# One pool of seven PSUM banks, with new step orders in the first, middle and last batches, in an attention and mixture-of-experts kernel

### What does this kernel compute?

```python
x = L0_attn_x                                   # (16, 1024, 256), 16 heads of 16
q, k, v = split(x @ W_qkv); q, k = rope(q), rope(k)
att = causal_mask(einsum('bhtd,bhsd->bhts', q, k) / sqrt(16))
y = einsum('bhts,bhsd->bhtd', softmax(att), v).reshape(B, T, d) @ W_o
x = layernorm(x + y)
gate = softmax(x @ Wg + bg)                     # 8 experts, the top 2 kept, then normalized
y = einsum('bsi,eoi->bseo', x, We) + be         # all experts computed
x = layernorm(x + einsum('bso: sum over e of gate_sparse * y'))
```

### What was edited?

The three `ST` banks and the four shared banks become one pool of seven. The bank of each step no longer comes from turn-taking but is written behind it in the table ("/3"); only the part before the first table still takes turns. A step of TensorE now waits for the step that used its bank last, of either kind. The tables of the early stage, the first batch, the middle batches and the last batch have new orders; the table of the end has its steps listed with banks. The work of the steps is the same. Two stretches of the middle table stand below in both versions; the other tables are rewritten in the same manner.

```diff
-NB = 4
-NS = 3
+NB = 7
...
+    return [(kind, *map(int, place)) for kind, *place in (word.partition("/")[0].split(".") for word in table.split())]
+
+
+def placed(table):
+
+    words = (word.partition("/") for word in table.split())
+    return dict(zip(steps(table), (int(b) if b else None for _, _, b in words)))
+
...
-MIDDLE = steps("""
...
-ST.14.0 ST.14.1 B.1.4.0 B.1.4.1 YT.0.1 MOE.0.0.1 MASK.12 ST.14.2 ST.14.3 B.0.10.0 B.0.10.1 PV.12 MASK.13
-ST.15.0 ST.15.1 B.0.10.2 B.0.10.3 PV.13 ST.15.2 ST.15.3 B.0.11.0 B.0.11.1 MOE.0.0.2 MASK.15 B.0.11.2 B.0.11.3
-  MASK.14
-ST.16.0 ST.16.1 MOE.0.0.3 MC.0 ST.16.2 ST.16.3 B.1.4.2 B.1.4.3 PV.14 PV.15
-ST.17.0 ST.17.1 MT.0 MOE.0.1.0 B.1.5.0 B.1.5.1 ST.17.2 ST.17.3 YE.1.0 MOE.0.1.1 B.2.0.0 B.2.0.1
-ST.18.0 ST.18.1 MOE.0.1.2 ST.18.2 ST.18.3 B.2.0.2 B.2.0.3 PV.16 B.2.1.0 B.2.1.1 R1.1
-ST.19.0 ST.19.1 B.2.1.2 B.2.1.3 PV.17 ST.19.2 ST.19.3 ROPE.1.1 B.1.5.2 B.1.5.3 MOE.0.1.3 B.1.6.0 B.1.6.1
-ST.20.0 ST.20.1 PV.18 CAST.1.0 B.1.6.2 B.1.6.3 ST.20.2 ST.20.3 MOE.0.2.0
-ST.21.0 ST.21.1 B.1.7.0 B.1.7.1 PV.19 ST.21.2 ST.21.3 B.1.7.2 B.1.7.3 MOE.0.2.1
...
-ST.34.0 ST.34.1 MASK.33 GT.1 ST.34.2 ST.34.3 B.2.7.0 B.2.7.1 PV.33 BE.1.1 BE.1.0 MOE.1.0.0
-ST.35.0 ST.35.1 B.2.7.2 B.2.7.3 MOE.1.0.1 MOE.1.0.2 B.3.3.0 B.3.3.1 MASK.34 ST.35.2 ST.35.3 MASK.35 MOE.1.0.3
-  ROPE.1.3 MOE.1.1.0
-ST.36.0 ST.36.1 B.2.8.0 B.2.8.1 MOE.1.1.1 ST.36.2 ST.36.3 B.2.8.2 B.2.8.3 PV.34
-ST.37.0 ST.37.1 B.2.9.0 B.2.9.1 PV.35 YE.2.1 B.3.3.2 B.3.3.3 N2.0 ST.37.2 ST.37.3 MASK.37 MOE.1.1.2 MOE.1.1.3
-  VP.0 MASK.36 CAST.1.2
...
+MIDDLE_TABLE = """
...
+ST.12.0/2 ST.12.1/6 MASK.11 PV.10 PV.11 GB.0 ST.12.2/3 ST.12.3/4
+ST.13.0/2 ST.13.1/0 VCOPY.3 B.0.11.0/1 B.0.11.1/5 WO.1.0/6 B.0.11.2/3 B.0.11.3/4 ST.13.2/1 ST.13.3/0 GT.0/2
+  WO.1.1/5 MASK.12 MASK.13 MC.0 BE.0.0/6 BE.0.1/1 MOE.0.0.0/0 MOE.0.0.1/2 YE.0.1 MOE.0.0.2/3 MOE.0.0.3/4 R1.1
+  MT.0/5 MOE.0.1.0/6 MOE.0.1.1/1 N1A.1 MOE.0.1.2/0
+ST.14.0/2 ST.14.1/3 ST.14.2/4 ST.14.3/5 B.1.6.2/6 B.1.6.3/1 PV.12 PV.13
+ST.15.0/2 ST.15.1/3 ST.15.2/0 ST.15.3/4 MASK.14 B.2.0.0/5 B.2.0.1/6 MASK.15 YT.0.1/1
+ST.16.0/2 ST.16.1/3 B.2.0.2/5 B.2.0.3/0 B.2.1.0/6 B.2.1.1/4 PV.14 PV.15 ST.16.2/1 ST.16.3/2 ROPE.1.0 B.1.7.0/0
+  B.1.7.1/5
+ST.17.0/3 ST.17.1/6 MOE.0.1.3/4 B.1.7.2/1 B.1.7.3/2 B.1.8.0/5 B.1.8.1/3 MOE.0.2.0/6 ROPE.1.1 MOE.0.2.1/0 YE.1.0
+  ST.17.2/4 ST.17.3/1 B.1.8.2/2 B.1.8.3/5 MOE.0.2.2/3 MOE.0.2.3/6
+ST.18.0/4 ST.18.1/1 ST.18.2/0 ST.18.3/2 B.1.9.0/5 B.1.9.1/3 PV.16 B.2.1.2/4 B.2.1.3/6
+ST.19.0/1 ST.19.1/5 B.1.9.2/3 B.1.9.3/0 PV.17 B.2.2.0/2 B.2.2.1/4 ST.19.2/6 ST.19.3/1 B.1.10.0/3 B.1.10.1/5
+  CAST.1.0 MOE.0.3.0/0
+ST.20.0/2 ST.20.1/6 B.2.2.2/4 B.2.2.3/1 ST.20.2/3 ST.20.3/5 PV.18 B.2.3.0/2 B.2.3.1/0
+ST.21.0/6 ST.21.1/4 PV.19 B.2.3.2/3 B.2.3.3/1 B.2.4.0/5 B.2.4.1/6 ST.21.2/2 ST.21.3/4 MOE.0.3.1/0 MOE.0.3.2/3
+  MOE.0.3.3/2 MASK.20
...
+ST.32.0/6 ST.32.1/4 B.3.3.0/3 B.3.3.1/5 ROPE.1.2 PV.31 B.2.6.0/1 B.2.6.1/0 B.3.3.2/2 B.3.3.3/6 ST.32.2/3
+  ST.32.3/4 MOE.1.0.1/5 MOE.1.0.2/3
+ST.33.0/1 ST.33.1/4 ST.33.2/0 ST.33.3/2 MOE.1.0.3/6 ROPE.1.3 MOE.1.1.0/5 MOE.1.1.1/1 MOE.1.1.2/4 MOE.1.1.3/0
+  MOE.1.2.0/3
+ST.34.0/2 ST.34.1/0 MASK.32 ST.34.2/5 ST.34.3/4 B.3.4.0/1 B.3.4.1/6 PV.32
+ST.35.0/2 ST.35.1/0 B.3.4.2/3 B.3.4.3/5 ST.35.2/4 ST.35.3/1 MASK.33 PV.33 MASK.34
+ST.36.0/2 ST.36.1/6 B.2.6.2/0 B.2.6.3/1 MASK.35 ST.36.2/4 ST.36.3/3 MASK.36 N2A.0 PV.34 PV.35 B.3.5.0/0
+  B.3.5.1/2 B.3.5.2/5 B.3.5.3/6 MOE.1.2.1/1 MOE.1.2.2/4
...
+TABLES = {"early": EARLY_TABLE, "first": FIRST_TABLE, "mid": MIDDLE_TABLE, "last": LAST_TABLE, "post": POST_TABLE}
+ORDERS = {seg: steps(table) for seg, table in TABLES.items()}
+PLACED = {seg: placed(table) for seg, table in TABLES.items()}
@@ -329,8 +375,8 @@
 
     out = {}
     for seg in SEGMENTS:
-        for n, step in enumerate(s for s in plan(seg) if s[0] in BANKED):
-            out[seg, step] = n % NB
+        for n, step in enumerate(step for step in plan(seg) if step[0] in ("ST", *BANKED)):
+            out[seg, step] = PLACED[seg][step] if seg in PLACED else n % NB
     return out
 
 
@@ -355,6 +401,8 @@
                     add(name, seg, step)
             if step[0] in BANKED:
                 add(f"bank{bank(seg, step)}", seg, step)
+            if step[0] in ("ST", *BANKED):
+                add(f"users{bank(seg, step)}", seg, step)
             if step[0] == "LOAD":
                 add(f"stack{stack_of(seg, step)}", seg, step)
             if step[0] == "MT":
@@ -437,6 +485,20 @@
     return Count(seg, NMID - 1 if seg == "mid" else None)
 
 
+def user_before(c, step):
+
+    users = f"users{bank(c.seg, step)}"
+    here = BOOK[users, c.seg]
+    n = here.index(step)
+    while n == 0:
+        if c.seg == "pre":
+            return None, None
+        c = earlier(c)
+        here = BOOK.get((users, c.seg), [])
+        n = len(here)
+    return c, here[n - 1]
+
+
 def latest(c, step):
 
     while step not in plan(c.seg):
@@ -515,7 +577,6 @@
         gates = picked
         gates_parts = sb("gates_parts", [P, 4, NR], F32R)
 
-        st = [ctx.enter_context(nc.psum_tensor(f"scores{i}", [P, CH], F32)) for i in range(NS)]
         pv = ctx.enter_context(nc.psum_tensor("attend", [P, CH], F32))
         bk = [ctx.enter_context(nc.psum_tensor(f"bank{i}", [P, CH], F32)) for i in range(NB)]
 
@@ -784,7 +845,7 @@
                             done(act, c, "attended", ("PV", n - NW))
                         elif c.seg not in START:
                             act.wait_ge(S["attended"], c.from_start("attended", n))
-                    act.activation(weights[:, n % NW, hh, c0:CH], st[(QUAD * n + hh) % NS][:, c0:CH], ACT.Exp,
+                    act.activation(weights[:, n % NW, hh, c0:CH], bk[bank(c.seg, step)][:, c0:CH], ACT.Exp,
                                    scale=DH ** -0.5).then_inc(S["weights_ready"], 1)
                 elif kind == "YE":
                     s, qc = a
@@ -1071,14 +1132,17 @@
 
             def work(c, batch, kind, *a):
                 step = (kind, *a)
-                if kind in BANKED:
+                if kind in ("ST", *BANKED):
                     nb = bank(c.seg, step)
                     b, fu = bk[nb], full[nb]
 
                 def room():
 
-                    if c.seg != "pre" or BOOK[f"bank{nb}", "pre"].index(step) > 0:
-                        pe.wait_ge(free[nb], c.below(f"bank{nb}", step, 1))
+                    then, user = user_before(c, step)
+                    if user and user[0] == "ST":
+                        pe.wait_ge(S["weights_ready"], then.at("weights_ready", user))
+                    elif user:
+                        pe.wait_ge(free[nb], then.at(f"bank{nb}", user))
 
                 if kind == "END" and c.seg == "pre":
                     pe.wait_ge(S["const_v"], CONST_V)
@@ -1137,9 +1201,8 @@
                     c0 = score_width(kb, qc)
                     if it == 0 and hh == 0:
                         pe.wait_ge(S[f"maxrow{s}"], c.so_far(f"maxrow{s}", step, ROW_LOADS))
-                    if c.seg not in START or QUAD * n + hh >= NS:
-                        pe.wait_ge(S["weights_ready"], c.below("weights_ready", step, NS))
-                    pe.matmul(st[(QUAD * n + hh) % NS][:, c0:CH], pair(k_stack, MROWS, s, hh, slice(kb * P, (kb + 1) * P)),
+                    room()
+                    pe.matmul(b[:, c0:CH], pair(k_stack, MROWS, s, hh, slice(kb * P, (kb + 1) * P)),
                               pair(q_stack, MROWS, s, hh, slice(qc * CH + c0, (qc + 1) * CH)), start=True, stop=True) \
                         .then_inc(S["scores_ready"], 1)
                 elif kind == "PV":
```

More of the change, by code:

```diff
@@ L97, in steps @@
 def steps(table):
[L99 to L120, removed]
@@ L181 @@
[L181 to L187, removed]
@@ L221 @@
-ST.43.0 ST.43.1 B.2.11.2 B.2.11.3 PV.41 B.3.7.2 B.3.7.3 ST.43.2 ST.43.3 MC.2 MOE.1.3.3
-ST.44.0 ST.44.1 LOAD.3 B.3.8.0 B.3.8.1 VP.1 N2.1 B.3.8.2 B.3.8.3 ST.44.2 ST.44.3 PV.42 B.3.9.0 B.3.9.1
-ST.45.0 ST.45.1 R2.1 MT.2 VP.2 ST.45.2 ST.45.3 MASK.45 N2A.1 B.3.9.2 B.3.9.3 PV.43 B.3.10.0 B.3.10.1 MASK.44
-ST.46.0 ST.46.1 YT.3.0 VP.3 B.3.10.2 B.3.10.3 ST.46.2 ST.46.3 PV.44 B.3.11.0 B.3.11.1 MASK.46
-ST.47.0 ST.47.1 B.3.11.2 B.3.11.3 ST.47.2 ST.47.3 MASK.47 PV.45
-""")
-LAST = steps("""
-ST.0.0 ST.0.1 B.0.0.0 B.0.0.1 PV.46 PV.47 B.0.0.2 B.0.0.3 YE.3.1 ST.0.2 ST.0.3 B.0.1.0 B.0.1.1 B.0.1.2 B.0.1.3
@@ L272 @@
-ST.42.0 ST.42.1 N2A.0 MOE.1.3.0 ST.42.2 ST.42.3 MOE.1.3.1 MOE.1.3.2
-ST.43.0 ST.43.1 PV.41 ST.43.2 ST.43.3 MOE.1.3.3
-ST.44.0 ST.44.1 N2.1 ST.44.2 ST.44.3 PV.42
-ST.45.0 ST.45.1 R2.1 ST.45.2 ST.45.3 MASK.45 N2A.1 PV.43 MASK.44
-ST.46.0 ST.46.1 YT.3.0 ST.46.2 ST.46.3 PV.44 MASK.46
-ST.47.0 ST.47.1 ST.47.2 ST.47.3 MASK.47 PV.45
-""")
-POST = steps("""
-PV.46 PV.47 YE.3.1 XR.0 XR.1 YT.3.1 HT.0.0 HT.0.1 WO.0.0 WO.0.1 HT.1.0 HT.1.1 R1.0 N1A.0 WO.1.0 WO.1.1 ZT.0.0
-  ZT.0.1 R1.1 GL.0 N1A.1 GLT.0 GA.0 GB.0 GT.0 BE.0.0 BE.0.1 MOE.0.0.0 MOE.0.0.1 MOE.0.0.2 MOE.0.0.3 MOE.0.1.0
-  MOE.0.1.1 MOE.0.1.2 MOE.0.1.3 MOE.0.2.0 MOE.0.2.1 MOE.0.2.2 MOE.0.2.3 MOE.0.3.0 MOE.0.3.1 MOE.0.3.2 MOE.0.3.3
```

(103 more changed lines are left out.)

219 lines of the change are left out of this document (101 added, 118 removed).

### Where does the old version spend its time?

How to read it: one execution, slowest core, us unless ns; L and a number is a source line. 1 busy time by engine, 2 the same in 40 slices (tenths; PEclk the granted TensorE clock), 3 DMA queues, 4 the chain that set the end, 5 groups by cost and what they waited for, 6 DMA issues and landing times.

```text
span 3111.8 us, 58478 instructions
## 1 busy us (share of the span) xinstructions
PE 2962.5 (95%) x18752; PEld 1400.9 (45%) x18752; DVE 2656.9 (85%) x8449; ACT 1812.8 (58%) x4125; POOL 1053.1 (34%) x1295
## 2 busy tenths in 40 slices
...
DMA packets 136930, 143.84 MB, mean 46 GB/s; under 512 B 29080, under 2 KB 111280, under 8 KB 136368
## 3 DMA queue, kind: packets, MB, share of 16 engines
...
## 4 chain that ended last, share of the span: by engine, by line
PE 79%; DVE 13%; issue 4%; DMA 1%; ACT 1%; POOL 0%; SPq 0%; DVEq 0%; ACTq 0%; POOLq 0%
PE bank L1068 26%; PE attend L1164 16%; PE bank L1125 10%; PE scores L1142 9%; PE bank L1105 6%; PE bank L1114 4%; DVE maxima L919 3%; PE bank L1188 3%; DVE bank L916 3%; PE bank L1172 2%; PE bank L1093 1%; DMA x_in<-in_x 1%; PE bank L1179 1%; PE bank L1196 1%; PE bank L1228 1%
## 5 line engine op out<-in xcount | busy, mean ns | idle before, releaser
L787 ACT ACTIVATE weights<-scores 128x512 f32<-128x512 f32 (+3 forms) x3072 | 1330.8, 492 | 836.2 <-PE scores L1142 828.5
L916 DVE CUSTOM_DVE_ANT_0 bank<-bank,far_q 128x128 f32<-128x128 f32 (+3 forms) x2048 | 956.2, 516 | 147.3 <-PE bank L1125 136.2
L919 DVE TENSOR_REDUCE maxima<-bank 128x1 f32<-128x512 f32 x1024 | 646.7, 682 | 50.1 <-PE bank L1125 47.7
L1164 PE MATMUL attend<-weights,values 128*32 128x512 f32 (+3 forms) x6144 | 655.4, 513 | 0.0
L1125 PE MATMUL bank<-k_stack,q_stack 48*128 48x512 f16 (+3 forms) x3072 | 581.2, 340 | 44.3 <-DVE maxima_hi L916 16.8
L706 POOL TENSOR_SCALAR_AFFINE_SELECT weights<-weights 128x512 f32<-128x512 f32 x512 | 320.8, 636 | 883.8 <-ACT weights L787 883.8
L1142 PE MATMUL scores<-q_stack,k_stack 51*128 51x512 f16 (+3 forms) x3072 | 564.2, 337 | 20.9 <-ACT weights L787 10.7
L1125 PEld LDWEIGHTS bank<-k_stack,q_stack 48*128 48x128 f16 x3072 | 174.4, 95 | 478.3 <-issue 315.3
L1142 PEld LDWEIGHTS scores<-q_stack,k_stack 51*128 51x128 f16 x3072 | 169.8, 94 | 448.9 <-ACT weights L787 256.5
L1068 PE MATMUL bank<-wexp_hi,zT_hi 128*128 128x512 f32 x1024 | 366.7, 439 | 2.2
L695 POOL TENSOR_TENSOR rope<-rope,cos_sb 128x512 f32<-128x512 f32 x124 | 158.5, 1278 | 519.3 <-DVE rope_swap L963 519.3
...
## 6 DMA issues: line engine op xcount, KB each, us to landing
parts_scratch<-parts SPq DMA_DIRECT2D x128, 256.0 KB, 2.1
...
```

What stands on the lines that cost most here:

```text
L787: act.activation(weights[:, n % NW, hh, c0:CH], st[(QUAD * n + hh) % NS][:, c0:CH], ACT.Exp, scale=DH ** -0.5).then_inc(S["weights_ready"], 1)
L916: dve.tensor_tensor_reduce(out=b[:, 0:w], in0=b[:, 0:w], in1=far_q[:, CH - w:CH], scale=1.0, scalar=-SENTINEL, op0=ALU.add, op1=ALU.max, a ...
L919: dve.tensor_reduce(dst, b[:, 0:w], AX.X, ALU.max).then_inc(fr, 1)
L1164: last = pe.matmul(pv[32 * j:32 * j + 32, c0:CH], values[:, (s + 1) % SLOTS, o:o + 32], weights[:, n % NW, j, c0:CH], start=kb == 0, stop= ...
```

### How fast was the old version?

| | |
|---|---|
| measured time, median of 3 runs | 3101.74 us (3098.32 to 3104.47) |
| profiled execution, its own time | 3113.54 us |
| span of the profiled execution | 3111.8 us |
| TensorE busy (PE) | 2962.5 us, 95% |
| VectorE busy (DVE) | 2656.9 us, 85% |
| ScalarE busy (ACT) | 1812.8 us, 58% |
| GpSimd busy (POOL) | 1053.1 us, 34% |
| chain that ended last | PE 79%, DVE 13%, issue 4% |

### What was predicted before the run?

TensorE was taken to bound the middle batches. From 3102 us, 67 us came off for fewer changes, 12 us went back for new waits and 13 us came off for the first and last batches: 3034 us, range 2975 to 3098 us.

### Faster or slower?

The kernel now needs 5.1% less time.

The changed kernel takes 2940.91 us, median of 4 runs (2939.6 to 2941.85), against 3100.03 us for the kernel before on the same chip: 0.9487 of it, 95% interval 0.9471 to 0.9503, so 159 us or 5.1% less. The forecast was 3034 us with 3098 us as its upper and 2975 us as its lower end.

The account below looks back on a forecast made before the run.

Parts of the forecast that it names:

- TensorE bounds the middle and loses time where it changes between float16 score blocks and 32-bit steps: Middle batches: 19 fewer changes at 0.2 to 0.3 us each save 4 to 6 us a period, 55 to 80 us in 14.
- 10 to 15 us of this would be given back to new waits: Middle batches: some 10 to 15 us of the saving lost, as VectorE would be 93% busy and paces long B groups.
- the first batch would gain about 10 us: First batch: loose stretches at a granted clock of 0.66; new order with more B work early gives about 10 us.
- the last batch would gain some 3 us: Last batch: a gain of some 3 us, stated without further reckoning.
- the end would not change: End of the kernel, after the last batch: a gain of nothing.

### Why the time fell more than forecast

**The main cause.** Over the whole kernel the new orders and the pool of seven banks pay only together (the first batch alone gains from either, as told below). The new orders group the matmul steps of the experts and the score blocks, and the pool with a bank chosen for each step lets the groups run with few waits: TensorE stands openly idle for 53 us of the 14 middle periods, and for 298 us with the new orders on the old banks. With the orders alone on the old banks (three for the transposed scores, four for the rest) the kernel took 3434.2 us, 11% more than before; with the pool alone, its banks in turn, and the old orders, 3131.8 us, 1% more; with both, banks still in turn, 2999.3 us; with a written bank for each step, 2940.9 us, against 3100 us before.

**That TensorE bounds the middle and loses time where it changes between float16 score blocks and 32-bit steps: right.** The forecast counted 93 unbroken runs of score blocks in the old middle table and 74 in the new one (exactly, 93 and 73), priced a change at 0.2 to 0.3 us, and gave the period 4 to 6 us. It fell by 5.9 us, from 181.9 to 176.0 us (the forecast took the period as 194 us, 1/16 of the span, which did not enter the sum; the start and the end are longer than their share): 3.4 us of it in the MOE steps, 1.8 us in the score blocks, 0.7 us in the rest. By the traces an MOE step takes 1.59 us from its first matmul to the next step when score blocks stand on both sides, and 1.36 us when MOE steps do. Moving eleven MOE steps of the middle table out of their groups again made those steps 0.23 us longer each and the kernel 3015.5 us, against the 2940.9 us with the groups; 2.6 us of the 5.5 us a period stand in the MOE steps, some 0.9 us in the added changes on the side of the score blocks, and the other 2 us are waits. Up to 17 us of the 82 us of the middle are the clock instead: its records show 34 us at the half level in the 14 periods before, none after.

**That 10 to 15 us of this would be given back to new waits: wrong in sign, for a reason that the forecast had in hand.** VectorE went from 91% busy in a middle period (163.8 of 180.8 us) to 93% (163.7 of 175.9), as forecast, but the score blocks got shorter, from 48.2 to 46.4 us a period, not longer. The give-back is real with banks in turn: the same orders then have 49.6 us of score blocks, and the period is 180.0 us. Writing the bank of each step takes it away, 58 us in all. The forecast counted seven banks as seven banks and gave the written placement no term of its own.

**That the first batch would gain about 10 us: wrong, the largest miss.** It gained 62.7 us, from 175.4 to 112.7 us. The forecast read a granted clock of 0.66 in the stretch from 200 to 300 us and gave clock and waits of the batch 10 us in all. The work was the same, and VectorE needed 113 of the 175 us; neither engine was full, each waited for the other (VectorE 49 us for B matmuls, now 6 us), and TensorE, pausing, was granted half its 2.4 GHz for 102 us of the batch (mean 0.71). A PV step of 128x512 ahead of a score block took 1.87 us at the half level and 0.98 to 1.00 us at the full one. The new order mixes the B steps of two head groups, no stretch of the batch is at the half level any more, and VectorE is now the bound, busy 95%. Fewer changes are not the cause here, as the runs of score blocks rose from 41 to 52. The new order with the old banks brought the batch to 136.2 us, the pool with the old order to 161.1 us. With the first batch alone put back to its old order, on six banks, the kernel took 2991.8 us and the batch 166.4 us at 0.78; 96 small extra matmuls that added 35 us of TensorE work to that batch then lifted the clock to 0.91 and made it only 1.2 us longer. The 102 us at the half level can hold at most 51 of the 62.7 us; the rest, at least 11 us, is waits and pauses. How the two share it exactly stays open, and so does which of the new places of the steps ended the waits. The Trainium skill, "Perfetto Trace Analysis", section "Matmul Optimizations", says that TensorE's power follows its use and that matmuls should stand back to back in batches. The trace of the first batch agrees: the open idle time of TensorE fell from 24 to 7 us, and its granted clock rose from 0.71 to 1.00.

**That the last batch would gain some 3 us: wrong, and a part could have been counted.** It gained 23.4 us (164.8 to 141.4). Its table has 87 runs of score blocks before and 59 after; 28 fewer at the forecast's own 0.2 to 0.3 us are 6 to 8 us. The MOE steps fell by 3.6 us and the score blocks by 14.8 us, from 50.1 to 35.3 us. The old order was the middle one with half of the B steps left out, so the ST stood closer together on their three banks. Open idle time fell by 6 us, and up to 5 us is the clock, which was at the half level for 10 us before and is at the full one now. How the rest of the 14.8 us divides between waits and changes stays open. With the banks in turn the last batch took 144.9 us, with the new order on the old banks 170.1 us.

**That the end would not change: right**, 98.3 to 99.2 us.

**The sum.** Forecast 68 us, measured 159 us. Of the 172 us between the two traces, the first and last batches hold 86 us, where the forecast had 13 us, and the middle 82 us, where it had 54 us net.
